# Splitting the weighted sum of a decoder layer's cross-attention between VectorE and GpSimd

**Profiler page.** The page is one execution under the profiler, slowest core; times in us unless marked ns, Lnnn a source line. Parts: engine busy times, 40 slices in busy tenths (PEclk is TensorE's granted clock), DMA queues, the critical chain, the costliest instruction groups (busy, mean ns, idle before and its releaser), DMA issues.

```text
span 374.6 us, 6758 instructions
## 1 busy us (share of the span) xinstructions
PE 291.7 (78%) x1704; PEld 239.5 (64%) x1705; DVE 221.1 (59%) x816; ACT 194.4 (52%) x415; POOL 152.5 (41%) x228
## 2 busy tenths in 40 slices
PE   2999978789579789999589959953796579898910
PEld 1967754556568568878477849842684568787710
DVE  1673334645244899878388657996265545555505
ACT  2346745445259679766366537631642346575600
POOL 7169866834521000103410540073048565665620
PEclk9999999989859999999999979995669699999965
DMA  7999990000002241000100010011212122221138
GB/s 208 314 189 199 204 194 15 0 0 2 0 0 86 85 126 45 1 2 20 38 0 0 28 31 0 2 44 50 52 35 66 36 66 79 66 65 39 37 87 249
DMA packets 37354, 25.83 MB, mean 69 GB/s; under 512 B 3325, under 2 KB 34498, under 8 KB 37200
## 3 DMA queue, kind: packets, MB, share of 16 engines
q1 hardware_dynamic: 32912, 20.24, 24.9%
q0 software_dynamic: 2304, 4.24, 3.5%
q10 hardware_dynamic: 2112, 1.05, 1.0%
HBM read 11.65 MB, written 14.39 MB: 69 GB/s over the span
## 4 chain that ended last, share of the span: by engine, by line
PE 34%; another core or an unknown queue 32%; DVE 9%; POOL 6%; ACT 5%; DMA 5%; issue 5%; SPq 2%; POOLq 0%; DVEq 0%; ACTq 0%
PE bank L256 5%; POOL y L504 4%; PE bank L257 4%; PE bank L258 4%; PE num L258 3%; PE num L257 3%; PE num L256 3%; PE num L1076 3%; DMA wkv_sb<-in_wkv 2%; PE num L1280 2%; PE num L1150 2%; DVE X L937 2%; PE bank L1083 2%; PE bank L1076 1%
## 5 line engine op out<-in xcount | busy, mean ns | idle before, releaser
L1211 PEld LDWEIGHTS num<-kvw_sb,q 128*128 128x128 f32 x512 | 66.5, 194 | 31.6 <-issue 25.7
L1211 PE MATMUL num<-kvw_sb,q 128*128 128x130 f32 (+1 forms) x512 | 71.8, 284 | 17.6 <-DVE X L937 13.0
L937 DVE SCALAR_TENSOR_TENSOR X<-num,rden,X 128x128 f32<-128x128 f32 (+1 forms) x256 | 72.1, 345 | 5.3 <-DVE rden L933 1.1
L533 POOL DMA_INDIRECT dispatched<-rows,slot_i x32 | 31.3, 979 | 66.0 <-DVE slot_i L1010 57.1
L560 POOL DMA_INDIRECT expert_out<-yo,meta x40 | 39.2, 981 | 41.6 <-ACT yo L717 26.7
L677 ACT ACTIVATE relu_z<-bank 128x512 f32<-128x512 f32 x64 | 37.9, 592 | 33.6 <-PE bank L258 25.7
L576 ACT ACTIVATE q<-relu_z 128x512 f32<-128x512 f32 x64 | 40.4, 631 | 5.9 <-issue 0.4
L256 PE MATMUL bank<-y2T_hi,feat_hi 128*128 128x512 f32 (+1 forms) x64 | 31.5, 492 | 4.8 <-DVE feat_lo L732 2.6
L1053 DVE TENSOR_TENSOR hid<-bank,silu_g 128x256 f32<-128x256 f32 x40 | 17.0, 424 | 22.5 <-ACT silu_g L708 20.5
L256 PE MATMUL num<-wd_hi,hT_hi 128*128 x80 | 24.4, 305 | 6.8 <-ACT yo L717 6.4
L708 ACT ACTIVATE silu_g<-bank 128x256 f32<-128x256 f32 x40 | 15.3, 384 | 21.7 <-PE bank L258 18.4
(11 more groups left out here) (211 smaller groups left out, 673.0 us busy)
## 6 DMA issues: line engine op xcount, KB each, us to landing
dispatched<-pad_row SPq DMA_DIRECT2D x3, 2795.0 KB, 34.4
xb<-dispatched SPq DMA_DIRECT2D x40, 65.0 KB
wgu_raw<-in_wgu SPq DMA_DIRECT2D x8, 256.0 KB, 2.6
y_back<-expert_out SPq DMA_DIRECT2D x8, 256.0 KB, 4.4
X<-in_x ACTq DMA_DIRECT2D x4, 256.0 KB, 7.1
wkv_sb<-in_wkv SPq DMA_DIRECT2D x4, 256.0 KB, 7.8
wqo_sb<-in_wqo SPq DMA_DIRECT2D x1, 1024.0 KB, 10.2
wd_raw<-in_wd SPq DMA_DIRECT2D x8, 128.0 KB, 2.8
```

The lines of the kernel that those rows point to most:

```text
L533: g.indirect_dma_start(out=xs, out_offset=bass.IndirectOffsetOnAxis(ap=slot_i[:, t, k:k + 1], axis=0), in_=rows[:, k, t, :], in_offset=Non ...
L937: v.scalar_tensor_tensor(tile_of(n, t), banks[:, t // 2, t % 2, 0:P], rden[:, h % 2, t:t + 1], tile_of(n, t), ALU.mult, ALU.add).then_inc( ...
L1211: nc.tensor.matmul(num[:, 2 * (h % 2) + t // 2, HA * (t % 2):HA * (t % 2 + 1)], q[:, h % 4, part], kvw_h, start=True, stop=True).then_inc( ...
```

**Timings so far.**

| what | before |
|---|---|
| time, median of 3 runs | 376.71 us (374.92 to 378.07) |
| profiled execution, its time | 376.44 us |
| profiled execution, its span | 374.6 us |
| busy: TensorE / VectorE / ScalarE / GpSimd | 291.7 / 221.1 / 194.4 / 152.5 us |
| weighted sums of VectorE, line 937 | 256, 72.1 us busy, 345 ns mean |
| TensorE's numerators waiting for `X` of VectorE, in all | 13.0 us, 17 times |
| granted TensorE clock, mean | 0.912 |
| attention stage, 64 units | from about 111 to 256 us |

**Computes.**

```python
q = jnp.einsum('bld,dhk->blhk', query_input, Wq)
qp = _relu_kernel(q, proj)                      # relu(ratio * q @ proj) + eps, 128 features
num = jnp.einsum('blhm,bhmd->blhd', qp, kvs)    # kvs, ks_sum: from the 77 context rows
den = jnp.einsum('blhm,bhm->blh', qp, ks_sum)
att = num / den[..., None]
x = x + jnp.einsum('blhd,hdk->blk', att, Wo)
```

**Patch.** For heads 0 to 9 of each batch, one VectorE operation multiplies the numerators of all four tiles by their reciprocals into one of three `share` buffers, and one GpSimd operation adds that buffer into the four tiles of `X`. Heads 10 to 15 keep the four fused operations. TensorE now waits for `scaled` where a share was made. The first fused head of a batch waits until GpSimd's ten sums are done. GpSimd's third norm and last second norm move to the head of a batch.

```diff
+SHARES = 3
+POOL_HEADS = 10
+DVE_HEADS = H - POOL_HEADS
+            share = sc("share", [P, SHARES, POS])
+        def tiles_of(n):
+            return X[:, TPB * n:TPB * (n + 1), :].rearrange("p t c -> p (t c)") if isinstance(n, int) else \
+                X[:, bass.ds(n * TPB, TPB), :].rearrange("p t c -> p (t c)")
-        PE_MIXER, PE_OUT, PE_Y2, ACT_Y2, DVE_Y2, POOL_LN2 = 1, 2, 6, 6, 3, 2
+        PE_MIXER, PE_OUT, PE_Y2, ACT_Y2, DVE_Y2, POOL_LN2 = 1, 2, 6, 6, 3, 0
-        POOL_NORM = 3
+        POOL_NORM = 0
+        def wait_read(eng, n, h, t):
+            if h < 0:
+                n, h = n - 1, h + H
+            if isinstance(n, int) and n < 0:
+                return
+            if h >= POOL_HEADS:
+                eng.wait_ge(att_done, (n * DVE_HEADS + h - POOL_HEADS) * TPB + t + 2)
+            elif t == 0:
+                eng.wait_ge(scaled, n * POOL_HEADS + h + 1)
@@ GpSimd, attention(n, m), behind the scatters of head k
+                    if k < POOL_HEADS:
+                        wait_alone(pool, scaled, n * POOL_HEADS + k + 1)
+                        if k:
+                            wait_alone(pool, added, n * POOL_HEADS + k)
+                        part = tiles_of(n)
+                        g.tensor_tensor(part, part, share[:, k % SHARES, :], ALU.add).then_inc(added, 1)
@@ VectorE, weighted_sum(n, h)
-                v.reciprocal(rden[:, h % 2, :].rearrange("p (b t) -> p b t", t=2), banks[:, :, :, P]).then_inc(rden_done, 1)
-                wait_past(dve, att_done, f * TPB)
+                inverse = rden[:, h % 2, :].rearrange("p (b t) -> p b t", t=2)
+                v.reciprocal(inverse, banks[:, :, :, P]).then_inc(rden_done, 1)
+                if h < POOL_HEADS:
+                    i = n * POOL_HEADS + h
+                    if h >= SHARES:
+                        dve.wait_ge(added, i - SHARES + 1)
+                    dve.wait_ge(rden_done, f + 1)
+                    v.tensor_tensor(share[:, h % SHARES, :].rearrange("p (b t c) -> p b t c", b=2, t=2), banks[:, :, :, 0:P],
+                                    inverse.unsqueeze(3).broadcast_to([P, 2, 2, P]), ALU.mult).then_inc(scaled, 1)
+                    return
+                if h == POOL_HEADS:
+                    dve.wait_ge(added, n * POOL_HEADS + POOL_HEADS)
+                else:
+                    dve.wait_ge(att_done, (n * DVE_HEADS + h - POOL_HEADS) * TPB)
                 dve.wait_ge(rden_done, f + 1)
@@ TensorE, numerators(n, h)
                     if t % 2 == 0:
-                        wait_past(pe, att_done, (f - 2) * TPB + t + 2)
+                        wait_read(pe, n, h - 2, t)
```

More of the change, by code:

```diff
@@ L223, in decoder_kernel @@
         z_full, relu_done, q_done = map(sem, ("z_full", "relu_done", "q_done"))
-        num_done, rden_done, att_done = sem("num_done"), sem("rden_done"), sem("att_done")
+        num_done, rden_done, att_done, scaled, added = map(
+            sem, ("num_done", "rden_done", "att_done", "scaled", "added"))
         tb_full = sem("tb_full")
@@ L940, in third_moments @@
             def third_moments(m):
-                wait_alone(dve, att_done, m * H * TPB + H * TPB)
+                wait_alone(dve, att_done, m * DVE_HEADS * TPB + DVE_HEADS * TPB)
                 for t in range(TPB):
@@ L1273, in _ @@
             pe.wait_ge(table_step, WORDS_EARLY)
-            pe.wait_ge(att_done, NB * H * TPB)
+            pe.wait_ge(att_done, NB * DVE_HEADS * TPB)
             pe.wait_ge(moe_split, 2 * E)
```

**After the run.** Run time went up by 2.5%.

The change made the kernel slower: 387.24 us (median of 10 runs) against 378.26 us (10 runs), a ratio of 1.0254 with a 95% interval of 1.0218 to 1.0289. The profiled execution took 388.99 us with a span of 387.2 us (from its first to its last instruction), where the one before had 376.44 and 374.6 us.

A forecast was written before the change was run, and what follows sets the result against it. The prediction took VectorE (batches 0, 3) and TensorE (1, 2) to lead, with waits between and TensorE's work as next floor. Savings of 3, 2, 2 and 3 us, 10 in all, gave 367 us, range 359 to 376.

The forecast's parts named there:

- What bounds the stage: Attention stage: no engine busy throughout; VectorE leads batches 0 and 3, TensorE 1 and 2; TensorE's work is the next floor.
- the gain of 10 us: Attention stage, four batches: 3 us for batch 0, 2 each for batches 1 and 2, 3 for batch 3.
- One term behind it: VectorE's sums in 40 units: 1.38 us replaced by one 0.69 us operation, saving 0.69 us a unit, about 7 a batch.
- The price of GpSimd's add: GpSimd's add of 512 columns: half of its 2.38 us subtraction of 1024 columns, 1.2 us.
- That it fits in a unit: GpSimd's add of 1.2 us in the attention stage fits in a unit of about 1.9 us.
- the scatters of the routed rows: GpSimd's eight scatters of 0.98 us behind its ten adds: start at most 1 us later relative to the routing.
- What is added lies on GpSimd: Attention stage: the added work is GpSimd's, adds of 1.2 us each, ten standing ahead of eight scatters.
- The rival that was named: GpSimd's adds stretch to 2.4 us, VectorE waits about 5 us each batch, about 384 us; slower by over 1%: 0.14.

**Why the prediction was wrong.**

**The cause.** While GpSimd's ten adds a batch run, certain VectorE operations that work on SBUF alone are held until the add ends. The change takes 17.4 us of sums off VectorE and gives about 21 us back in operations it does not touch: the weight split went from 419 to 1230 ns, the norm of the rows from 342 to 726 ns, casts of 8 columns from 172 to about 705 ns. With the adds cut to one column and everything else left, the kernel took 369.55 us where the kernel before took 377.33; with full adds on unrelated buffers beside the unchanged sums it took 393.25 us. A gain of some 8 to 10 us and a loss of some 16 to 18 us make the 387.24 us.

**What bounds the stage, and the gain of 10 us.** The prediction counted 3 + 2 + 2 + 3 us for four batches, bounded by TensorE's own work. With the adds cut to one column the batches were 9.8 us shorter (138.84 to 129.03). The total held, in part by luck. One term behind it was too large: four sums of 345 ns were counted as 1.38 us, while they overlap and take 1.13 us in a row (72.1 us for 64 units), so a unit saved 0.44 us, not 0.69. And a term that was not counted helped: in that run the granted clock of the last two batches was 1.00 and 0.96, against 0.95 and 0.89 before, and TensorE was busy 3.6 us less in them.

**The price of GpSimd's add.** Half of a 1024-column subtraction, 1.2 us, was close: 1.33 us on average. That it fits in a unit was right too, as VectorE waited for adds only 1.3 us in all. So was the expectation that the scatters of the routed rows would hardly start later against the routing: they still waited for its last cast, by about 0.9 us a batch.

**The step that failed.** It is "What is added lies on GpSimd". The adds were priced on the engine that runs them, at 1.2 us each in a unit with room for them, and what they cost VectorE was left at nothing in the sum. In its place the runs showed about 21 us of stretched VectorE operations, and 17.7 us of time: 387.24 us with full adds, 369.55 with one-column adds. The row that could have warned was in reach: the operations that run beside the sums (the split and the norm, VectorE lines 1030 and 951 of the kernel before) read and write SBUF alone, as GpSimd's add does.

**The rival that was named.** A slower time, with a chance of 0.14, was to come from a clash of the two engines over the same memory. It had the right memory and almost the right time, 384 us, but the wrong victim: GpSimd's add was to stretch to 2.4 us and VectorE to wait for the adds before a batch's first fused head. In fact the add went to 1.66 us at most, that wait was 1.3 us, and it was VectorE's own short operations that stretched. That its time came near is luck.

**Why 4 us more on VectorE became 8.5 us of time.** The saved sums lay partly in slack, under TensorE's work; the held operations lie on chains. In batch 0 VectorE leads, and a unit with a weight split went from about 2.25 to 2.8 us (from one `wgu_lo` to the next). In batches 1 to 3 the held norm, casts and products stand in the routing, in which one operation waits for the one before, and TensorE transposes the rows only when they are normed. These are waits of the attention stage after (who waited for whom: us in all, times, longest); TensorE's transposing of rows is among the work of line 1115:

```profile
PE num L1250 <- DVE share L967: 9.7, 16, 1.2
...
PE num L1250 <- DVE X L976: 7.5, 8, 2.3
...
PE bank L1115 <- DVE rows L990: 2.3, 2, 1.2
```

And the same waits with the adds cut to one column:

```profile
PE num L1250 <- DVE X L976: 4.4, 4, 1.4
...
PE num L1250 <- DVE share L967: 2.4, 5, 1.1
```

TensorE's numerators waited 9.7 + 7.5 = 17.2 us for VectorE's sums and shares, where it had been 13.0; with one-column adds it was 6.8. The transposing of the rows waited 2.3 us for the norm. That batches 1 to 3 lost by the chain of the routing is argued from these rows; no run moved the routing alone. With batch 0 left as before, the three lost 3.0 us, at clocks near those before (0.95, 0.96 and 0.91 against 1.00, 0.95 and 0.89); in the changed kernel they lost 4.2, and batch 2 had a clock of 0.88 there.

**What to carry to other kernels.**

Before work moves from VectorE to GpSimd, list what VectorE runs beside it. Here the sums and shares, which read their large input from PSUM, went on undisturbed (345 and 692 ns); the split and the routing product, with two SBUF inputs, waited for a GpSimd operation that reads SBUF, and the SBUF-to-SBUF norms and casts waited for one that only writes as well, however short they were. The cost of a collision is then set by the length of GpSimd's operation, and a GpSimd operation on spare buffers, put into the old kernel, measures it before anything is rewritten.

**What the runs showed of the hardware.**

In these cases VectorE and GpSimd exclude each other for whole operations, and whichever starts first keeps the other waiting: the add went from 1.27 to 1.65 us behind the split `wgu_lo`, and the split `wd_lo` from 0.42 to 1.50 us behind the add. Reading and writing differ: beside a GpSimd fill of 1.29 us `wd_lo` took 420 ns, beside an add of 1.34 us 1230. The Trainium skill, SBUF — State Buffer, section Who interferes with whom, says the same: a VectorE operation with two SBUF inputs contends with a GpSimd operation that reads SBUF, "not with one that only writes it", while copies, casts and tensor-scalar operations that can use both of VectorE's ports contend with GpSimd either way. The runs here agree for the split, the product, the norm and the casts; none of them timed a copy.

Not expected was how little the size of the held operation matters: a cast of 8 columns, 172 ns by itself, took 0.88 us on average in the three batches where an add ran beside it. Nor is every operation on SBUF alone held: four searches for the eight largest routing values (`MAX8`) started at 172.34 us and took 0.37 us in all beside an add that ran from 172.37 to 173.64, and 0.38 us in the kernel before.
